# The joints of a four-layer kernel: the next norm beside the products above, the output projections inside the attentions, the masks on GpSimd

## The chip, the cores and the metric

The kernel runs on one core of a Trainium2 chip, as one program. The metric is the device time of one execution in microseconds (us): 4244.41 is the median of three runs of the kernel before.

## What is computed

Four layers on x of 2048 tokens by 512 columns (f32). Each layer normalises x, and adds an attention-like part and a feed-forward part, both taken from the same normalised x:

```python
for attn, ffn in ((L0_attn, L0_ffn), (L1_attn, L1_ffn), (L2_attn, L2_ffn), (L3_attn, L3_ffn)):
    xn = layernorm(x)
    x = x + attn(xn) + ffn(xn)
# L0_attn: q * cumsum(k * v) * sigmoid(g), each a linear map of xn
# L0_ffn:  w = lut[idx] (16 values); down(silu(gate(xn)) * up(xn)), 1376 hidden
# L1_attn: compressed q, k, v of 128; rotary; 8 heads of 16, causal; out 128 -> 512
# L1_ffn:  integer weights, (wq - 128) * scale; 1408 hidden
# L2_attn: as 1 sequence element attends to itself: xn @ Wv.T @ Wo.T
# L2_ffn:  64 experts of 128, 4 per token, and a shared expert of 1024
# L3_attn: rotary, 16 heads of 32, causal; out 512 -> 512
# L3_ffn:  16 heads of 32 with one shared key and value per token, causal
```

## The kernel before

x stays in SBUF as 128 partitions by 4 chunks of 128 columns by 2048 tokens; the tokens are worked in 4 blocks of 512 (`b`). Each stage is a program of its own (an `nc.Block`): PE, ACT, DVE, POOL and SP (which issues DMAs) each get a list of instructions written by hand, semaphores order them across engines, and all engines meet at the program's end. PSUM has 8 banks of 512 columns.

Stages, with the lines that the change touches: `layer0_attention`; `layer0_ffn` (L620), whose gate and up products go by pieces looked up from the table, followed by 16 groups of down products (L684, four per block, 11 products each) which DVE adds to x out of a stash that SP loads back (L727); `layer1_blocks` (L1322), which for each token block takes the norm, projects (L283 with `wp`), rotates queries and keys with the tables in `wave` (loaded on ACT's queue, L1421), and runs the feed-forward with `wf`, integer weights that DVE widens in thirds (L1479); attention 1 (L809), which moves its heads between partitions with DMAs on POOL's queue (`MoveHeads`, L1204 and L1206); `project_out` (L1286), the output projection as a program of its own; `layer2_blocks` (L1671), which combines `wv` and `wo` into `wvo` first, takes the norm, the router (`wr`) and the shared expert (`s_gate`, `s_up`, `s_down`); the experts; layer 3's blocks; attention 3 with both of layer 3's attentions (8 quads of 4 heads); and `project_out` again, which stores the result.

A norm (class `Norm`) is a chain across engines: POOL adds the chunks of x (L189, L191), PE spreads their mean (L205), DVE subtracts it, POOL adds the squares, PE spreads the variance (L216), ACT takes the root, and DVE scales (L259).

In `attention`, a quad is four heads; a step is one tile of 128 keys against a block of up to 512 queries for the four heads of a quad, 40 steps a quad, of which 16 are diagonal. PE's order in a step: four score products with keys `kf` and queries `qf` (L1059; and L1065, which subtracts the running maximum, where heads are 32 wide), products for the maximum of later queries (L1025 and L1027, from `kst` and `qst`, reduced by DVE at L1140), the weighing of the values with the step before's exponentials `expT` (L1079), and the mask of the next step:

```python
for g in range(G):                                      # L1039
    pe.matmul(k.ps[:, g, at:at + P], k.ident_b[:, :], k.maskT_b[:, :],
              start=True, stop=False, skip_group_check=True)
```

ACT takes two exps of 128x1024 a step (L1118), and evacuates finished outputs (L1108). Attention 1 begins with memsets of the padding rows, `qst` and `kst` on POOL (L1127, L1128), `kf` and `qf` on DVE, and SP starts loading after all four. The maxima of a block go from SBUF to HBM and back on SP's queue (`put_max`, L973) before the scores that need them; in front of the first `put_max` stand the loads of `finish.pairs`.

Of the kernel before, what the change touches and what calls it, by code (L numbers as in the profile page):

```python
# [19 lines left out]
P = 128  # L20
T = 2048
# [85 lines left out]
class Core:  # L107


    def __init__(self, nc, ctx, io):  # L110
# [8 lines left out]
        self.mask_b, self.maskT_b = sb("mask_b", [P, P], BF16), sb("maskT_b", [P, P], BF16)  # L119
# [22 lines left out]
class Norm:  # L142


    def __init__(self, core, ctx, layer, buffers=1, into=None, pooled_from=0):
        self.core, self.layer, self.into, self.pooled_from = core, layer, into, pooled_from
        nc = core.nc

        def sb(name, shape):
            return ctx.enter_context(nc.sbuf_tensor(f"{name}{layer}", shape, F32))  # L150

        self.xc = sb("xc", [P, C, TB])
        self.std = sb("std", [P, TB])
        self.rstd = sb("rstd", [P, TB])
        if into is None:
            self.both = [sb(f"xn_{n}_", [P, C, TB]) for n in range(buffers)]
            self.xn = self.both[0]
        self.xs = sb("xs", [P, 2, TB])
        self.sums0 = core.x_summed.base
        core.x_summed.base += 2 * (NB - pooled_from)  # L160
# [139 lines left out]
def setup(core):  # L300

    nc, k = core.nc, core
    with nc.Block() as block:
# [5 lines left out]
        def _(dve):  # L309
# [4 lines left out]
            dve.wait_ge(k.const.sem, 6)  # L314
# [3 lines left out]
        def _(pool):  # L318
            pool.memset(k.ident[:, :], 0.0).then_inc(k.const.sem, 1)
            pool.memset(k.mask_b[:, :], 0.0).then_inc(k.const.sem, 1)  # L320
            pool.memset(k.maskT_b[:, :], 0.0).then_inc(k.const.sem, 1)
            pool.wait_ge(k.const.sem, 3)
# [6 lines left out]
            pool.affine_select(out=k.maskT_b[:, :], in_=k.maskT_b[:, :], compare_op=ALU.is_ge, fill=NEG,  # L329
                               base=0, pattern=[[1, P]], channel_multiplier=-1).then_inc(k.const.sem, 1)  # L330


def layer0(core):
# [12 lines left out]
    with ExitStack() as ctx:  # L346
# [12 lines left out]
        with ExitStack() as inner:  # L359
            layer0_ffn(core, inner, xn, look)  # L360
# [101 lines left out]
def layer0_attention(core, ctx, xn, look):  # L462
# [19 lines left out]
    zero = sb("zero", [P, D])  # L482
# [130 lines left out]
def clear_slots(sp, core, zero, cleared):  # L613

    for n in range(4):
        sp.dma_start(core.io["slots_x"][n * SLOTS // 4:(n + 1) * SLOTS // 4, :].rearrange("(p s) n -> p s n", p=P),
                     zero[:, :].unsqueeze(1).to_broadcast([P, SLOTS // 4 // P, D])).then_inc(cleared.sem, 16)


def layer0_ffn(core, ctx, xn, look):  # L620
# [11 lines left out]
    back = sb("x_back0", [P, 2, C, TB])  # L632
# [18 lines left out]

    with nc.Block() as block:
        @block.sync
        def _(sp):
# [4 lines left out]
            sp.wait_ge(saved.sem, 16 * NB)  # L659
            for b in range(NB):  # L660
# [847 lines left out]

def layers2and3(core):

# [876 lines left out]
```

## Time and profile before

| | us |
|---|---|
| median of 3 runs (lowest, highest) | 4244.41 (4240.63, 4251.92) |
| the profiled execution | 4242.03 |
| its span | 4240.3 |
| mean granted clock of PE in the span | 0.964 |
| PE busy, share of the span | 92% |
| layer 0, down products | 591.9 to 743.2 |
| layer 1, blocks | 746 to 1301.9 |
| attention 1 | 1302.2 to 1624.3 |
| layer 1, output projection | 1626.0 to 1642.9 |
| layer 2, blocks | 1643.1 to 2090 |
| attention 3 | 2815 to 4180 |
| layer 3, output projection | 4180.5 to 4237.9 |

The span is what the hardware profiler recorded of one execution, and the execution's own time is 1.7 us more. Busy time is counted per engine, and a row's bracket tells how long the engine was idle before the group and what released it.

### The profile page before, as it was taken

The numbers are of one execution on the slowest core, as the hardware profiler recorded it, in microseconds if no ns is written. First come the engines' busy times: TensorE is split into PE (matmuls) and PEld (weight loads), VectorE is DVE, ScalarE is ACT, GpSimd is POOL, SyncE is SP. The second block draws the span as 40 slices with busy tenths as digits, with TensorE's granted clock in tenths as the row PEclk, the third lists the DMA queues.
The fourth block names the chain that finished last, engine by engine and source line by source line (L and its number), as shares of the span: only waits on it lengthen the run. The fifth ranks groups of instructions, "written<-read, shape, count | busy, mean of one in ns | idle before, by whom it ended". The sixth has DMA issues, their size and how long they took to land. (4 is left out here: it accounts for less than half of the span.)

```text
span 4240.3 us, 50066 instructions
## 1 busy us (share of the span) xinstructions
PE 3885.4 (92%) x19748; PEld 1630.5 (38%) x19748; DVE 2055.6 (48%) x3982; ACT 1317.7 (31%) x1887; POOL 324.5 (8%) x338
## 2 busy tenths in 40 slices
PE   7999999699996987999988499988899999999998
PEld 3444444344442223444466244432233333333333
DVE  6665530322114763333122366646666666677661
ACT  4456630111111552111022122213344444444442
POOL 1100000100002011222100322100000000000000
PEclk8999999899997998999999699989999999999999
DMA  6010000200001202100299433231021010000001
GB/s 254 9 52 20 19 34 13 106 15 5 10 15 35 35 12 84 38 22 16 99 343 346 158 113 107 90 98 46 24 54 46 24 39 17 24 23 18 24 2 40
DMA packets 132078, 268.19 MB, mean 63 GB/s; under 512 B 19716, under 2 KB 63108, under 8 KB 129632
## 3 DMA queue, kind: packets, MB, share of 16 engines
q1 hardware_dynamic: 108192, 216.16, 15.8%
q0 software_dynamic: 12288, 28.21, 2.2%
q10 hardware_dynamic: 11392, 20.98, 1.3%
q8 instruction: 141, 2.31, 0.2%
q14 instruction: 65, 0.53, 0.0%
HBM read 181.57 MB, written 89.06 MB: 64 GB/s over the span
## 5 line engine op out<-in xcount | busy, mean ns | idle before, releaser
L1140 DVE TENSOR_REDUCE part_max<-ps 128x1 f32<-128x512 f32 (+2 forms) x1600 | 898.1, 603 | 467.1 <-PE ps L1027 460.1
L1118 ACT ACTIVATE expT<-ps 128x1024 f32<-128x1024 f32 (+3 forms) x800 | 673.0, 893 | 930.0 <-PE ps L1065 802.4
L1027 PE MATMUL ps<-kst,qst 128*128 128x512 bf16 (+4 forms) x1600 | 476.7, 360 | 51.9 <-DVE part_max L1140 39.2
L1059 PE MATMUL ps<-qf,kf 32*128 32x512 f32 (+3 forms) x3200 | 411.2, 584 | 21.3 <-ACT expT L1118 17.9
L283 PE MATMUL ps<-xn,wf 128*128 128x512 f32 x832 | 361.9, 596 | 10.7 <-DVE wf L1479 10.7
L283 PE MATMUL ps<-xn_all,w_ring 128*128 128x512 f32 (+1 forms) x704 | 302.4, 592 | 2.8 <-PEq L496 2.8
L1079 PE MATMUL ps<-expT,ones 128*32 128x512 f32 (+3 forms) x2560 | 292.2, 528 | 0.0
L419 ACT ACTIVATE cand<-bit,table,step 128x256 f32<-128x256 int32 x528 | 265.7, 587 | 14.0 <-DVE bit L435 14.0
L283 PE MATMUL ps<-xn_all,wa 128*128 128x512 f32 x512 | 230.5, 612 | 29.0 <-DVE qg L598 19.1
L1027 PEld LDWEIGHTS ps<-kst,qst 128*128 128x128 bf16 (+1 forms) x1600 | 133.9, 99 | 312.7 <-DVE part_max L1140 232.5
L283 PEld LDWEIGHTS ps<-xn,wf 128*128 128x128 f32 x832 | 158.8, 192 | 208.2 <-issue 197.3
L283 PEld LDWEIGHTS ps<-xn_all,w_ring 128*128 128x128 f32 (+1 forms) x704 | 132.1, 188 | 173.0 <-issue 173.0
L1025 PE MATMUL ps<-mask_b,ident_b 128*128 128x128 bf16 x640 | 146.8, 233 | 55.4 <-DMA qst<-q_p 32.2
L1025 PEld LDWEIGHTS ps<-mask_b,ident_b 128*128 128x128 bf16 x640 | 61.1, 97 | 344.2 <-DVE part_max L1140 250.0
L1059 PEld LDWEIGHTS ps<-qf,kf 32*128 32x128 f32 x3200 | 126.6, 185 | 121.2 <-issue 54.5
L453 DVE COPY_PREDICATED cand<-bits,cand 128x1024 f32<-128x1024 int32 (+2 forms) x198 | 166.6, 841 | 9.5
L283 PEld LDWEIGHTS ps<-xn_all,wa 128*128 128x128 f32 x512 | 100.5, 197 | 158.1 <-issue 136.5
L1485 DVE SCALAR_TENSOR_TENSOR h<-ps,s_hid,sg 128x512 f32<-128x512 f32 x44 | 33.0, 751 | 258.1 <-PE ps L283 258.1
L283 PE MATMUL ps<-h,wf 128*128 128x512 f32 x352 | 152.6, 593 | 1.2 <-issue 1.0
L1079 PE MATMUL ps<-expT,v_all 128*32 128x512 f32 (+3 forms) x1280 | 150.1, 541 | 0.0
L1079 PE MATMUL ps<-expT,v_one 128*32 128x512 f32 (+3 forms) x1280 | 150.0, 541 | 0.0
L1079 PEld LDWEIGHTS ps<-expT,ones 128*32 128x32 f32 x2560 | 82.6, 110 | 151.7 <-issue 146.2
(260 smaller groups left out, 4271.8 us busy)
## 6 DMA issues: line engine op xcount, KB each, us to landing
w_exp<-in_L_we SPq DMA_DIRECT2D x64, 768.0 KB, 5.2
slots_x<-zero SPq DMA_DIRECT2D x4, 4096.0 KB, 26.7
xe<-slots_x SPq DMA_DIRECT2D x64, 256.0 KB, 7.7
slots_y<-ye ACTq DMA_DIRECT2D x64, 256.0 KB, 6.6
qst<-q_p SPq DMA_DIRECT2D x128, 128.0 KB, 3.0
q_p<-halves SPq DMA_DIRECT2D x36, 256.0 KB, 2.9
idx<-in_L_idx SPq DMA_DIRECT2D x66, 128.0 KB, 2.0
wf<-in_L_wq SPq DMA_DIRECT2D x3, 2816.0 KB, 15.4
```

The source lines that it names most:

```text
L283: m = pe.matmul(out, weights(c), moving(c), start=c == 0, stop=c == chunks - 1)
L419: m = act.activation(self.cand[:, n % 2, q, :], self.bit0[:, n % 2, :], ACT.Identity, bias=self.table[:, 2 * q:2 * q + 1], scale=self.step ...
L453: dve.copy_predicated(self.cand[:, p, 0::stride, :], self.bits[:, p, q, :].unsqueeze(1).to_broadcast([P, n_out, PIECE]), self.cand[:, p, s ...
L1025: pe.matmul(k.ps[:, bank, width - P:width], k.ident_b[:, :], k.mask_b[:, :], start=True, stop=False, skip_group_check=True)
L1027: pe.matmul(k.ps[:, bank, 0:width], qst[0:K_M, b % 2, g, i * P:(i + 1) * P], kst[0:K_M, keys, 0 if quads[u].shared else g, c * TB:c * TB + ...
L1059: m = pe.matmul(k.ps[:, g, cols], kf[at:at + K_S, keys, j * P:(j + 1) * P], qf[at:at + K_S, slot, cols], start=not diagonal, stop=not whol ...
L1079: m = pe.matmul(k.ps[32 * g:32 * g + 32, 4 + n, cols], stationary, expT[:, s % 2, g, cols], start=j == 0, stop=j == TPB * (qb + 1) - 1, sk ...
L1118: act.activation(expT[:, s % 2, heads, span(s)], k.ps[:, heads, span(s)], ACT.Exp, scale=scale).then_inc(exp_done.sem, 1)
L1140: dve.tensor_reduce(part_max[:, b % 2, TPB * g + i, c:c + 1], k.ps[:, bank, 0:width], X_AXIS, ALU.max).then_inc(max_emptied.sem, 1)
L1485: dve.scalar_tensor_tensor(h[:, j, :], k.ps[:, grp.bank(g + 1), :], s_hid[:, 1, j:j + 1], sg[:, j % 2, :], ALU.mult, ALU.mult).then_inc(k. ...
```

## The change

1. **Setup** drops the tile `maskT_b` and its two POOL instructions. The zero tile that clears `slots_x` is half as wide, so the DMA writes runs of 1 KB.
2. **layer0_ffn**: the stash is loaded back into memory of `xn`, once the last gate or up product has been taken; the down products go round six banks; the norm of layer 1's first token block stands between the down products; layer 1's `wp` is loaded there too.
3. **layer1_blocks** starts with the projections. Its ACT and DVE wait for the small weights first, and `wave` is issued by ACT after that.
4. **Attention 1**: the memsets are split, and written as f32 words; the parts that the first block doesn't need come second, and SP and PE wait for those later (`ready_more`).
5. **Masks**, in both attentions: no mask in the score products. POOL zeroes the diagonal 128x128 of `expT` with `affine_select`, two heads at a time, and the weighing waits for both (`cut`).
6. **Output projections** run inside the attention programs (class `Out`, a ring of four banks). In attention 1 also the product of wv and wo and the norm of layer 2's first block; `wv`, `wo`, `wr` and `br` join `finish.pairs`. The head moves are issued one pair a step.
7. **layer2_blocks** loads `s_gate` and `s_up` in four column chunks of 512 KB each, with one wait a chunk.

The core of the diff:

```diff
 def layer0_ffn(core, ctx, xn, look, next_norm, next_w):
-    back = sb("x_back0", [P, 2, C, TB])
+    back = [xn[:, n, :].rearrange("p (c n) -> p c n", c=C) for n in range(2)]
+    next_norm.borrow(xn[:, 2:4, :])
+    def down_bank(i):
+        return 2 + i % 6
@@ SP @@
+            grp.wait_filled(sp, 0, LAST - 1)
...
+                if b == 1:
+                    load(sp, k, [(next_w[:, :, :, :], k.io["L1_w"])], first=True)
@@ PE, ahead of the down products of (b, oc) @@
+                    if (b, oc) == (1, 2):
+                        next_norm.tensor_mean(pe, 0)
+                    if (b, oc) == (2, 1):
+                        next_norm.tensor_var(pe, 0)
@@ layer1_blocks, PE, ACT, DVE @@
-            norm.tensor_mean(pe, 0)
-            norm.tensor_var(pe, 0)
-            pe.wait_ge(k.loaded.sem, k.loaded.base)
+            pe.wait_ge(k.loaded_first.sem, k.loaded_first.base)
-            norm.scalar(act, 0)
+            act.wait_ge(k.loaded.sem, k.loaded.base)
-            norm.vector(dve, 0)
+            dve.wait_ge(k.loaded.sem, k.loaded.base)
@@ attention, SP and PE @@
+                if not whole:
+                    sp.wait_ge(ready_more.sem, NMORE)
                 fetch_keys_halves(0, slice(TB, T))
...
+                        if b == 1 and not whole:
+                            pe.wait_ge(ready_more.sem, NMORE)
...
-                def masks(s):
...
-                                      qf[at:at + K_S, slot, cols], start=not diagonal, stop=not whole,
+                                      qf[at:at + K_S, slot, cols], start=True, stop=not whole,
...
+                    if s in diagonal_steps:
+                        pe.wait_ge(cut.sem, 2 * diagonal_steps.index(s) + 2)
...
+                finish.tensor(pe, evacuated, NBLOCKS)
@@ attention, POOL @@
-                    pool.memset(qst[64:128, :, :, :], 0.0).then_inc(ready.sem, 1)
-                    pool.memset(kst[64:128, :, :, :], 0.0).then_inc(ready.sem, 1)
-                finish.gpsimd(pool, o_raw, evacuated, NBLOCKS)
+                    pool.memset(kst[64:128, 0, :, 0:TB].bitcast(F32), 0.0).then_inc(ready.sem, 1)
+                    pool.memset(qst[64:128, :, :, :].bitcast(F32), 0.0).then_inc(ready.sem, 1)
+                    pool.memset(kst[64:128, 0, :, TB:T].bitcast(F32), 0.0).then_inc(ready_more.sem, 1)
+                    pool.memset(kst[64:128, 1, :, :].bitcast(F32), 0.0).then_inc(ready_more.sem, 1)
+                for s in range(NS):
+                    for pair in range(2 if s in diagonal_steps else 0):
+                        e = expT[:, s % 2, 2 * pair:2 * pair + 2, span(s).start:span(s).start + P]
+                        pool.wait_ge(exp_done.sem, 2 * s + pair + 1)
+                        pool.affine_select(out=e, in_=e, compare_op=ALU.is_ge, fill=0.0, base=0,
+                                           pattern=[[0, 2], [1, P]], channel_multiplier=-1).then_inc(cut.sem, 1)
+                    for g in range(G):
+                        if s - 1 - g in last_step:
+                            finish.gpsimd(pool, last_step.index(s - 1 - g), g, o_raw, evacuated)
...
+                finish.close(pool, NBLOCKS)
+                finish.pool(pool)
@@ MoveHeads, after the last weighing, on PE @@
+    def tensor(self, pe, evacuated, blocks):
+        pe.wait_ge(self.core.loaded.sem, self.core.loaded.base)
+        for b in range(NB):
+            if b == 2:
+                self.norm.tensor_mean(pe, 0)
+                pe.wait_ge(evacuated.sem, blocks)
+                self.combine(pe, 0)
+            if b == 3:
+                self.norm.tensor_var(pe, 0)
+            pe.wait_ge(self.divided.sem, b + 1)
+            for oc in range(C):
+                self.out.group(pe, b, oc)
+        self.combine(pe, 2)
@@ KeepHeads, on PE @@
+        pe.wait_ge(self.taken.sem, NB * C)
+        for b in range(NB):
+            for oc in range(C):
+                self.out.group(pe, b, oc)
@@ layer2_blocks, SP @@
+            for n in range(4):
+                cols = slice(n * HC, (n + 1) * HC)
+                for w, src in ((s_gate, "L2_sg"), (s_up, "L2_su")):
+                    sp.dma_start(w[:, :, cols], io[src][:, :, cols]).then_inc(shared_in[n].sem, 16)
```

How PE's order moves, at three places. The first is the end of layer 0 and the start of layer 1. Before, the two passes of the norm (`mean_w`, L205 and L216) come after the last down products (`w_down`), in the next program, ahead of the projections with `wp`:

```order
L684 MATMUL ps<-h,w_down 128x512 x7
L684 MATMUL ps<-x,w_down 128x512 x4
L652 UNCONDITIONAL_BRANCH
L1377 UNCONDITIONAL_BRANCH
L205 MATMUL ps<-xs,mean_w 128x512
L216 MATMUL ps<-xn_1,mean_w 128x512
L283 MATMUL ps<-xn_1,wp 128x512 x12
```

and now they stand between the down products, and the next program starts with the projections:

```order
L717 MATMUL ps<-x,w_down 128x512 x4
L224 MATMUL ps<-xn_all,mean_w 128x512
L717 MATMUL ps<-h,w_down 128x512 x7
...
L717 MATMUL ps<-x,w_down 128x512 x4
L235 MATMUL ps<-xn_1,mean_w 128x512
...
L717 MATMUL ps<-x,w_down 128x512 x4
L679 UNCONDITIONAL_BRANCH
L1522 UNCONDITIONAL_BRANCH
L302 MATMUL ps<-xn_1,wp 128x512 x12
```

The second is the end of attention 1, from the last weighing with `v_pad`, over the output projection (`w_out`), the passes of the norm and the product of `wo` and `wv`, to the router (`wr`). Before, with two program ends (the branches) on the way:

```order
L1079 MATMUL ps<-expT,v_pad 32x128 x4
L916 UNCONDITIONAL_BRANCH
L1302 UNCONDITIONAL_BRANCH
L283 MATMUL ps<-o_c,w_out 128x512 x16
L1291 UNCONDITIONAL_BRANCH
L1701 UNCONDITIONAL_BRANCH
L205 MATMUL ps<-xs,mean_w 128x512
L283 MATMUL ps<-wo,wv 128x512 x8
L216 MATMUL ps<-xn_2,mean_w 128x512
L283 MATMUL ps<-wo,wv 128x512 x8
L283 MATMUL ps<-wr,xn_2 128x64 x16
```

and now with one, and with the norm and the product between the projections:

```order
L1117 MATMUL ps<-expT,v_pad 32x128 x4
L302 MATMUL ps<-o_c,w_out 128x512 x8
L224 MATMUL ps<-xsearly,mean_w 128x512
L302 MATMUL ps<-wo,wv 128x512 x8
L302 MATMUL ps<-o_c,w_out 128x512 x4
L235 MATMUL ps<-v_pad,mean_w 128x512
L302 MATMUL ps<-o_c,w_out 128x512 x4
L302 MATMUL ps<-wo,wv 128x512 x8
L960 UNCONDITIONAL_BRANCH
L1827 UNCONDITIONAL_BRANCH
L302 MATMUL ps<-wr,v_pad 128x64 x16
```

The third is the end of attention 3. Before, the last diagonal step has the mask (`maskT_b`) ahead of its score, and the projection comes in a program of its own:

```order
L1040 MATMUL ps<-maskT_b,ident_b 128x128 x4
L1059 MATMUL ps<-qf,kf 128x128 x4
L1065 MATMUL ps<-m_row,ones_b 128x128 x4
L1079 MATMUL ps<-expT,v_one 32x256 x4
L1079 MATMUL ps<-expT,ones 32x128 x4
L916 UNCONDITIONAL_BRANCH
L1302 UNCONDITIONAL_BRANCH
L283 MATMUL ps<-o_kept,w_out 128x512 x64
```

and now the mask is gone and the projection follows the last weighing directly:

```order
L1095 MATMUL ps<-qf,kf 128x128 x4
L1101 MATMUL ps<-m_row,ones_b 128x128 x4
L1117 MATMUL ps<-expT,v_one 32x256 x4
L1117 MATMUL ps<-expT,ones 32x128 x4
L302 MATMUL ps<-o_kept,w_out 128x512 x64
L960 UNCONDITIONAL_BRANCH
```

## Rows read from the trace of the kernel before

**Rows 1.** The page, busy time, share and instructions of each engine.

```profile
PE 3885.4 (92%) x19748; PEld 1630.5 (38%) x19748; DVE 2055.6 (48%) x3982; ACT 1317.7 (31%) x1887; POOL 324.5 (8%) x338
```

**Rows 2.** Table by stretch: window length, busy PE PEld DVE ACT POOL, clock, DMA, GB/s.

```profile
3050.00:4130.00 1080.00, 1047.98 (x9464) 348.35 (x9460) 735.38 (x1298) 475.71 (x567) 0.00 (x0) 1.00 0.10 27
```

**Rows 3.** Timeline of a diagonal step of attention 3: start, busy, instruction, idle before.

```profile
3421.00 1.94 ACT L1118 ACTIVATE expT<-ps 128x1024 f32<-128x1024 f32 x2 [2.45 <-PE ps L1065]
...
3423.73 0.39 PE L1040 MATMUL ps<-maskT_b,ident_b 128*128 128x128 bf16 x4
...
3424.04 0.93 PE L1059 MATMUL ps<-qf,kf 32*128 32x384 f32 x8
...
3425.60 1.07 PE L1079 MATMUL ps<-expT,v_all 128*32 128x512 f32 x8
```

**Rows 4.** Groups by line over the whole span: busy, mean ns, idle before.

```profile
L1040 PE MATMUL ps<-maskT_b,ident_b 128*128 128x128 bf16 x640 | 63.1, 222 | 5.8 <-ACT expT L1118 5.7
```

**Rows 5.** Timeline near the end of attention 3, a step without maxima.

```profile
4164.23 1.94 ACT L1118 ACTIVATE expT<-ps 128x1024 f32<-128x1024 f32 x2 [1.78 <-PE ps L1065]
...
4167.57 1.07 PE L1079 MATMUL ps<-expT,v_one 128*32 128x512 f32 x8
```

**Rows 6.** Timelines of POOL and DVE in setup, layer 0 and the start of layer 1.

```profile
1.56 0.29 POOL L323 TENSOR_SCALAR_AFFINE_SELECT ident<-ident 128x128 f32<-128x128 f32 x1 [0.24 <-POOL maskT_b L321]
...
30.52 2.59 DVE L259 TENSOR_TENSOR xn_all<-xc,rstd 128x2048 f32<-128x2048 f32 x1
...
31.04 3.19 POOL L191 TENSOR_TENSOR xs<-xs 128x512 f32<-128x512 f32 x1
...
748.54 1.26 POOL L191 TENSOR_TENSOR xs<-xs 128x512 f32<-128x512 f32 x1
```

**Rows 7.** Timeline at the joint of layers 0 and 1, PE and DVE.

```profile
743.26 2.48 DVE L727 TENSOR_TENSOR x<-x_back,ps 128x512 f32<-128x512 f32 x4 [35.31 <-PE ps L684]
...
768.58 12.99 PE L283 MATMUL ps<-xn,wp 128*128 128x512 f32 x24 [6.49 <-DVE xn L259]
...
788.75 9.08 DVE L1479 TENSOR_SCALAR wf<-wf 128x5632 f32<-128x5632 int32 x3
...
794.89 5.49 PE L283 MATMUL ps<-xn,wf 128*128 128x512 f32 x6 [10.72 <-DVE wf L1479]
```

**Rows 8.** Tile wave in layer 1, landing times, one transfer for each token block.

```profile
DMA to landing us min/median/max: 4.4/4.4/12.1
```

**Rows 9.** Tile wf at the start of layer 1, its three raw transfers.

```profile
DMA to landing us min/median/max: 9.2/15.4/22.3
```

**Rows 10.** Timeline at the start of attention 1, POOL and PE.

```profile
1305.61 13.75 POOL L1128 MEMSET kst<- 64x16384 bf16 x1
...
1324.92 0.27 PE L1025 MATMUL ps<-mask_b,ident_b 128*128 128x128 bf16 x1 [23.83 <-DMA qst<-q_p]
...
1344.54 2.09 PE L1059 MATMUL ps<-qf,kf 32*128 32x512 f32 x8
```

**Rows 11.** DMA issues, 1643 to 1650 us: KB each, median us to landing.

```profile
wo<-in_L_wo SPq DMA_DIRECT2D x1, 1024.0 KB, 9.9
```

**Rows 12.** Timeline from attention 1's end to layer 2's shared expert.

```profile
1614.15 0.60 ACT L1108 ACTIVATE o_raw<-ps 128x512 f32<-128x512 f32 x1 [0.55 <-PE ps L1079]
...
1620.19 3.37 DVE L1221 RECIPROCAL rec<-s_c 128x256 f32<-128x256 f32 x2 [43.73 <-DMA s_c<-o_raw]
...
1643.16 2.33 POOL L189 TENSOR_TENSOR xs<-x 128x1024 f32<-128x1024 f32 x1 [24.31 <-POOLq L1291]
...
1654.43 8.66 PE L283 MATMUL ps<-wo,wv 128*128 128x512 f32 x16 [4.67 <-DMA wo<-in_L_wo]
...
1676.92 3.60 PE L283 MATMUL ps<-xn,s_gate 128*128 128x512 f32 x8
```

**Rows 13.** Timeline of the last projection, PE and DVE.

```profile
4180.52 56.59 PE L283 MATMUL ps<-o_kept,w_out 128*128 128x512 f32 x128 [6.26 <-PEq L916]
...
4233.72 0.75 DVE L1317 SCALAR_TENSOR_TENSOR x<-ps,b_out,x 128x512 f32<-128x512 f32 x1 [2.68 <-PE ps L283]
```

More of the change, by code:

```diff
@@ L1161, in take @@
                     dve.memset(free_note[:, 0:1], 0.0).then_inc(max_emptied.sem, 1)
+                LATER = 3 if whole else 3 + G - 1
                 if whole:
@@ L1266, in vector, with tensor, scalar, pool @@
         dve.tensor_tensor(xs, xs, o, ALU.add).then_inc(self.taken.sem, 1)
-def layer1(core):
-    nc, k, io = core.nc, core, core.io
-    with ExitStack() as ctx:
+    def tensor(self, pe, evacuated, blocks):
+        pe.wait_ge(self.core.loaded.sem, self.core.loaded.base)
+        pe.wait_ge(self.taken.sem, NB * C)
+        for b in range(NB):
+            for oc in range(C):
+                self.out.group(pe, b, oc)
+    def scalar(self, act):
+        pass
+    def pool(self, pool):
+        pass
@@ new lines, in first_adds, with last_adds, sync @@
+    def first_adds(self, dve):
+        pass
+    def last_adds(self, dve):
+        dve.wait_ge(self.taken.sem, 2 * NB * C)
+        for b in range(NB):
+            self.out.add(dve, b)
+    def sync(self, sp):
+        k = self.core
+        for b in range(NB):
+            for oc in range(C):
+                sp.wait_ge(self.out.joined.sem, C * b + oc + 1)
+                sp.dma_start(self.result.rearrange("(c p) t -> p c t", p=P)[:, oc, b * TB:(b + 1) * TB],
+                             k.x[:, oc, b * TB:(b + 1) * TB]).then_inc(k.stored.sem, 16)
+        sp.wait_ge(k.stored.sem, k.stored.base + 16 * NB * C)
@@ new lines, in layer1 @@
+def layer1(core, ctx, norm, wp):
+    nc, k, io = core.nc, core, core.io
+    v_pad = ctx.enter_context(nc.sbuf_tensor("v1_pad", [P, TT, 8, 32], F32))
+    wr, br = (ctx.enter_context(nc.sbuf_tensor("wr", [P, C, EXPERTS], F32)),
+              ctx.enter_context(nc.sbuf_tensor("br", [P, EXPERTS], F32)))
+    with ExitStack() as inner:
+        layer1_blocks(core, inner, v_pad, norm, wp)
+    free = v_pad[:, :, :, :].rearrange("p (a t) h d -> p a (t h d)", a=2)
+    xn, wvo = (free[:, n, :].rearrange("p (c n) -> p c n", c=C) for n in range(2))
+    next_norm = Norm(core, ctx, 2, placed=False, first=xn)
+    next_norm.count_sums()
+    with ExitStack() as inner:
@@ L1339, in layer1_blocks @@
     widened = Tally(nc, ctx, "widened")
-    norm = Norm(core, ctx, 1)
+    norm.place(ctx)
     split = Halves(core, ctx, "1", 2)
@@ L1499, in _ @@
         def _(pool):
-            for b in range(NB):
+            for b in range(1, NB):
                 norm.pool_x(pool, b)
@@ L2295, in program @@
         setup(core)
-        for n, layer in enumerate((layer0, layer1, layers2and3)):
-            if start <= n < upto:
-                layer(core)
-        if upto < 3:
-            dump(core)
-def dump(core):
-    nc, k = core.nc, core
-    with nc.Block() as block:
-        @block.sync
-        def _(sp):
-            sp.dma_start(k.io["out"].rearrange("(c p) t -> p c t", p=P), k.x[:, :, :]).then_inc(k.stored.sem, 16)
-            sp.wait_ge(k.stored.sem, k.stored.base + 16)
+        slots = [ctx.enter_context(nc.sbuf_tensor(name, [P, TOPK, TT], dt))
+                 for name, dt in (("slot_in", I32), ("slot_out", I32), ("share", F32))]
+        sent = Tally(nc, ctx, "sent")
+        with ExitStack() as inner:
+            wp = inner.enter_context(nc.sbuf_tensor("wp1", [P, 3, C, P], F32))
+            norm = Norm(core, inner, 1, placed=False)
+            layer0(core, norm, wp)
+            made = layer1(core, inner, norm, wp)
+            layer2(core, inner, slots, sent, *made)
+        with ExitStack() as inner:
+            experts(core, inner, sent)
+        layer3(core, slots[1], slots[2])
 def columns(v):
```

317 lines of the change are left out of this document (165 added, 152 removed).

## The prediction, made before the change was run

> **What bounds the kernel now.** The page's busy shares come first: TensorE (PE) works 92% of the span, VectorE (DVE) 48%, ScalarE (ACT) 31%, GpSimd (POOL) 8% [rows 1]. So a change pays either by taking work off PE or by closing one of the holes that make up the other 8%. The table by stretch shows the long attention of layer 3 as PE's: from 3050 to 4130 us PE is busy for 1047.98 of 1080 us at the full granted clock (1.00), and POOL not at all [rows 2]. Taking work off PE shortens that stretch nearly one for one, as long as whatever takes the work over comes in time. The holes lie where one program ends and the next begins, and the timelines of four such joints show them.
>
> **1. The masks leave PE.** In a diagonal step PE first writes the mask into PSUM with four products: they begin at 3423.73 and the score products at 3424.04, so they hold PE for 0.31 us [rows 3]. There are 640 such products [rows 4], which is 160 diagonal steps; 160 x 0.315 = 50.4 us. PE stands still for 3% of the stretch [rows 2], and in attention 1, with a lighter score, DVE holds it oftener, so that 5% of the saving may go into such waits: I take **-48**, with bounds of -40 and -51.
>
> POOL takes the masks over. It must zero the diagonal of the exponentials, two pieces of 128x2x128 a step, between an exp's end and the products that weigh the values with it. The nearest price is its select on 128x128 in f32 at setup, 0.29 us [rows 6]; twice the columns make 0.58 (an estimate, call it D). The two exps of a step are 0.97 us apart (1.94 for two), so the second cut ends D = 0.58 behind the second exp, or 2D - 0.97 behind it once D is over 0.97. How long there is: the exps end at 3421.00 + 1.94 = 3422.94 and the weighing begins at 3425.60, since PE meanwhile does products for the running maximum and the next score; without the masks 0.31 of that goes, and 2.34 us is left [rows 3]. Where no maxima are left, near the end, it is 4167.57 - 4166.17 - 0.32 = 1.08 [rows 5]. Both hide 0.58, so the cuts cost **0**. If DVE slows POOL, the trace has one price for it: the sum of two squares takes 3.19 us beside DVE's multiply of two SBUF operands and 1.26 later [rows 6], a factor of 2.5. Then D is 1.47 and the second cut ends 1.97 behind the exp, still within 2.34; only the steps that have no maxima, 12 at most by the program's order, lose 0.9 each, some 10 us. DVE's work in this attention is mostly a reduction of one PSUM operand, unlike that multiply, so I take 0.58.
>
> The Trainium skill, "GPSIMD Engine Reference", section "Key points", speaks against this part: GpSimd shares its SBUF interfaces with VectorE and contends with instructions that have two SBUF inputs. The 2.5 fold row agrees with it. By that rule alone the sum would be some 10 us less.
>
> **2. Joint of layers 0 and 1.** The last add of layer 0 ends at 743.26 + 2.48 = 745.74, but the first projection starts only at 768.58, as the norm of block 0 comes between; the feed-forward products start at 794.89, when DVE has rotated the queries and widened two thirds of the integer weights [rows 7]. The norm now runs beside layer 0's down products. Its four mean and variance passes still cost PE some 1.7 us (eight passes over 512 columns take 3.60 [rows 12]), so the program starts near 747.5 and the projections end near 761 instead of 781.57. DVE's rotation, however, needs the table `wave`. Before, ACT issued it after the norm; now it waits for the small weights and issues it near 753, right behind the three raw transfers. `wave` lands 4.4 us after its issue at best and 12.1 at worst [rows 8], and the raw thirds take up to 22.3 [rows 9], to about 772. I take 769.5, in the queue behind most of the raw bytes. From there 7.2 us of rotation (781.57 to 788.75) and two widenings of 3.03 [rows 7] lead to 782.8: **-12**. If `wave` lands at 757, the rotation ends at 768.2 behind the projections' 761, but the second third, at its median of 15.4 [rows 9], is there by 765, and the products start at 772.2 to 774: at most -22.7. If it lands behind all three: -10.
>
> **3. Start of attention 1.** POOL's memset of kst takes 13.75 us for 16384 columns, 0.84 ns each; qst's before it has a quarter as many, and PE starts at 1324.92, behind both [rows 10]. Split and taken as f32 words, 3072 words stand ahead of the start: 2.6 us in place of 17.2, and a little for the queue, so PE may start 14.4 us earlier. The scores, though, wait until the first maxima have gone to HBM and back on SP's queue, and now 2.3 MB for layer 2 stand in that queue ahead of them (wo alone, 1 MB, takes 9.9 us from issue to landing [rows 11]). I let 7.5 of the 14.4 go there: **-7**, bounds -5 (all 9 us of those bytes) and -14.4.
>
> **4. Attention 1 to the experts' layer.** Now the last evacuation starts at 1614.15 and the shared expert's first products at 1676.92, 62.8 us later [rows 12]. Between them lie the landing of the moved heads (1620.19), a program of output projections, a boundary, POOL's sums (1643.16), the wait for wo (to 1654.43), the product of wo and wv in two halves of 8 to 8.7 and the router [rows 12]. In the new order, in us behind 1614.15: heads landed 6.1; POOL's sums of 2.33 and 1.26 [rows 12, 6] until 9.8; mean on PE 10.8; first half of the combine at full rate 17.7; four projections at 3.4 a block until 21.1; variance 22.0; four more 25.4; second half 32.3; its copy and a boundary 33.4; router and transposes, which took 5.3 before the first gate product, and the masks on POOL: 39.7. The first two blocks' projections fit in the first 6 us. The gate weights' first chunks, 1 MB, are there 5.3 us behind the boundary by the pace of [rows 11], and are needed 6.2 behind it: no wait. 62.8 - 39.7: **-23**. Bounds: -15, if DVE's adds or a chunk of the gate weights hold PE, and -25.
>
> **5. The end.** PE waits 6.26 us at a boundary before the last projection and needs 56.59 us for 16 groups, held by DVE's adds and banks [rows 13]. Inside attention 3 it starts at once, about 4174.2, and 16 groups at 3.43 to 3.54 end near 4229 to 4231 in place of 4237.1: **-8** (7 to 8.5).
>
> **6. What costs nothing.** Dropped setup instructions; slots_x cleared in runs of half the length (the transfer is longer, but the queue it delays, for the index pieces, has about 17 us to spare); the stash loaded into xn's memory once the last gate product has read it, 30 us ahead of the add that needs it; six banks in a ring. LATER puts layer 1's reciprocals three steps on, behind moves spread over four steps, with nothing waiting for them inside the attention. If these covers were gone, each would cost at most a transfer's 4 to 7 us.
>
> **The sum**: -48 - 12 - 7 - 23 - 8 = -98 against the profiled execution's 4242.03, so **4144 us** (this execution stands 2.4 us below the median of 4244.41). With all bounds together it is -77 to -122, or 4165 to 4120.
>
> **The rivals.** (a) `wave` is served between the raw transfers, and joint 1 gives -22.7: 4133. For it: the two come from different queues (ACT and SP), and the transfers that it met before cost it 12.1 at worst [rows 8]. The Trainium skill, "DMA: Bandwidth & Descriptors", section "Queues, rings and completion order", has each engine take turns between queues by packets; no row here shows the two together. (b) DVE holds the attentions, and half of the masks' gain is lost: -98 + 24, or 4168. For it: DVE is busy for 735.38 of the 1080 us in [rows 2]; against it: PE's 97%. (c) The cuts come late and the masks give nothing: at D = 1.8 the second cut ends 2.63 behind the exp, 0.29 over the slack, or 46 us of 160 steps: 4192. (d) **Slower**: one cut costs twice the contended price, D = 2.94, as it would where a select over two runs that lie 512 columns apart goes at half the rate of a dense one and DVE is in its way as well. The second ends 4.91 behind the exp, 2.57 over the slack, and 160 x 2.57 = 411 against 98 gained: about 4555. It decides from D = 1.96, where the excess of 0.61 a step eats all 98. Against it: POOL has nothing else to do there (0.00 [rows 2]). (e) The gains come to nothing, with D close to 1.96.
>
> **How the numbers follow.** Chances: forecast 0.62, (a) 0.17, (b) 0.09, (c) 0.06, (d) 0.05, (e) 0.01. The range from 4118 to 4170 holds the forecast with its bounds, (a) and (b). About 0.3% (12.7 us) is what a measurement of this kernel can tell from no change; faster is 0.62 + 0.17 + 0.09 + 0.06 = 0.94, the same 0.01, slower 0.05.
>
> **What would show it.** Right: POOL's cuts at 0.4 to 0.7 us and no idle time of PE that the weighing puts down to them; diagonal steps of attention 3 shorter by about 0.31 us; feed-forward products of layer 1 near 783; wave landing near 769; the first score of attention 1 about 35 us behind that program's start in place of 42 (1344.54 less 1305.61, and 3.4 for qst's memset [rows 10]); 40 us from the last evacuation to the gate products; last products about 55 us behind the last weighing. Wrong: cuts over 1.65 us, PE idle before the weighing, a new wait of the gate products for their chunks, or scores that wait for maxima as long as the memsets took.

## The result and the profile after

The changed kernel takes 4183.59 us (median of four runs, 4177.07 to 4189.73) where the kernel before took 4246.32 beside it: a ratio of 0.9852, with a 95% interval from 0.9832 to 0.9872. It is faster by 1.5%, as forecast in sign, but by 63 us in place of 98, and outside the range of 4118 to 4170. The profiled execution took 4183.97 us, 58.1 less than that of the kernel before.

On the page, PE is still the busiest engine, and POOL has taken over 320 cuts of 0.41 us each:

```profile
PE 3824.9 (91%) x18934; PEld 1588.0 (38%) x19108; DVE 2053.8 (49%) x3985; ACT 1318.2 (32%) x1887; POOL 443.3 (11%) x658
...
L1173 POOL TENSOR_SCALAR_AFFINE_SELECT expT<-expT 128x256 f32<-128x256 f32 x320 | 129.0, 409 | 1559.5 <-ACT expT L1155 1556.4
```

Anchors that stand in both traces (the starts of the evacuations of `o_raw`, and the first products of a stage) give the 58 us term by term:

| term | forecast | measured | from |
|---|---|---|---|
| masks off PE, both attentions | -48 | -22.9 | first masks-on-PE run below against the changed kernel |
| other changes inside the attentions | 0 | +4.4 | the same run against the kernel before |
| joint of layers 0 and 1 | -12 | -7.8 | 787.11 against 794.89 [rows 7] |
| start of attention 1 | -7 | -9.1 | first score 1327.41 against 1344.54 [rows 10], less the 8.1 that it starts earlier |
| attention 1 to the first gate product | -23 | -18.1 | 44.7 us against 62.8 [rows 12] |
| the end | -8 | -7.7 | 58.3 us from the last evacuation to the span's end, against 66.0 |
| the rest (the experts' weights stream, layer 3) | 0 | +3 | what is left |

Each term is read from one trace of either kernel. In three later runs that leave attention 3 as it is in the changed kernel (e2, e3 and e9 below) it takes 1277.4, 1282.0 and 1278.6 us where the trace after has 1278.3, so a term of a few us is no firmer than that.

The timeline of a diagonal step in attention 3, with the first score of two neighbours. The columns are start, busy time, instruction, and idle time before it:

```profile
3540.18 0.41 POOL L1173 TENSOR_SCALAR_AFFINE_SELECT expT<-expT 128x256 f32<-128x256 f32 x1 [0.51 <-ACT expT L1155]
...
3540.52 0.49 PE L1076 MATMUL ps<-kst,qst 128*128 128x256 bf16 x2
...
3540.94 0.31 PEld L1095 LDWEIGHTS ps<-qf,kf 32*128 32x128 f32 x8 [0.32 <-issue]
3540.94 0.93 PE L1095 MATMUL ps<-qf,kf 32*128 32x384 f32 x8
...
3549.57 0.39 PE L1076 MATMUL ps<-kst,qst 128*128 128x512 bf16 x1 [0.21 <-DVE part_max L1192]
```

The cut ends at 3540.59, long before the weighing that needs it, so POOL was in time. But the score's first weights load at 3540.94, together with its first product, and PE's weight loader (PEld) had been idle for 0.32 us: between the last product of a maximum and the score stands a gap. And in the narrowest step, the product at 3549.57 waits for DVE.

The joint of layers 0 and 1:

```profile
746.83 2.48 DVE L763 TENSOR_TENSOR x<-xn_all,ps 128x512 f32<-128x512 f32 x4 [29.72 <-PE ps L717]
...
749.97 10.56 PE L302 MATMUL ps<-xn,wp 128*128 128x512 f32 x24 [3.18 <-PEq L679]
...
752.34 1.38 SPq L1515 DMA_DIRECT2D wf<-in_L_wq  x3
...
754.47 0.69 ACTq L1565 DMA_DIRECT2D wave<-in_L_wave  x1
...
774.07 0.69 DVE L1603 TENSOR_TENSOR mixed<-plain,wave 128x512 f32<-128x512 f32 x1 [22.16 <-DMA wave<-in_L_wave]
...
780.97 9.09 DVE L1623 TENSOR_SCALAR wf<-wf 128x5632 f32<-128x5632 int32 x3
...
787.11 13.19 PE L302 MATMUL ps<-xn,wf 128*128 128x512 f32 x24 [23.96 <-DVE wf L1623]
```

`wave` is issued at 754.47, behind the raw weights, and DVE's rotation waits for it until 774.07, 4.6 us later than forecast (1.9 of them because the down products begin at 593.8 for 591.9). The projections were done by 760.5.

The start of attention 1, and its end up to the shared expert:

```profile
1294.09 0.95 POOL L1165 MEMSET kst<- 64x1024 f32 x1 [160.50 <-POOLq L1504]
...
1302.33 0.26 PE L1074 MATMUL ps<-mask_b,ident_b 128*128 128x128 bf16 x1 [9.31 <-DMA qst<-q_p]
...
1318.51 0.32 SPq L1020 DMA_DIRECT2D m_rows<-m_sb  x1
...
1327.41 2.09 PE L1095 MATMUL ps<-qf,kf 32*128 32x512 f32 x8 [5.25 <-DMA qf<-m_rows]
...
1594.48 0.60 ACT L1145 ACTIVATE o_raw<-ps 128x512 f32<-128x512 f32 x1 [1.19 <-PE ps L1117]
...
1605.88 8.19 PE L302 MATMUL ps<-wo,wv 128*128 128x512 f32 x16
...
1621.64 7.03 PE L302 MATMUL ps<-wo,wv 128*128 128x512 f32 x16
...
1630.49 5.66 PE L302 MATMUL ps<-wr,v_pad 128*128 128x64 f32 x32 [1.83 <-POOL earlier L1705]
...
1639.15 3.60 PE L302 MATMUL ps<-v_pad,s_gate 128*128 128x512 f32 x8
```

PE starts 8.2 us behind POOL's first memset in place of 22.8 [rows 10, with the 3.44 of the memset before it], but the first score waits 5.25 us for the maxima on their way to HBM and back. At the other end the steps come in the order forecast, each 1 to 2 us later, and the router's products take 5.66 us where they took 3.76; the granted clock of the stretch from 1629 to 1640 us was 0.69, and 0.86 while the first half of the combine ran (8.19 us, where the second takes 7.03).

The last projection follows the last weighing at once:

```profile
4123.84 55.20 PE L302 MATMUL ps<-o_kept,w_out 128*128 128x512 f32 x128
```

### The profile page after: what moved, and what is told of

It is laid out like the page before. It is cut to its first block and busy times, and to the rows that moved or that the text cites. A ratio compares the mean times of both kernels' runs of the same rounds, so it can differ in the third digit from the quotient of the medians.

```text
span 4182.3 us, 49081 instructions
## 1 busy us (share of the span) xinstructions
PE 3824.9 (91%) x18934; PEld 1588.0 (38%) x19108; DVE 2053.8 (49%) x3985; ACT 1318.2 (32%) x1887; POOL 443.3 (11%) x658
## 5 line engine op out<-in xcount | busy, mean ns | idle before, releaser
L1076 PE MATMUL ps<-kst,qst 128*128 128x512 bf16 (+7 forms) x1426 | 435.7, 359 | 59.0 <-DVE part_max L1192 42.7
L1173 POOL TENSOR_SCALAR_AFFINE_SELECT expT<-expT 128x256 f32<-128x256 f32 x320 | 129.0, 409 | 1559.5 <-ACT expT L1155 1556.4
L1076 PEld LDWEIGHTS ps<-kst,qst 128*128 128x128 bf16 (+1 forms) x1600 | 135.2, 99 | 326.3 <-DVE part_max L1192 248.9
```

The costliest lines, as they stand in the source:

```text
L1076: pe.matmul(k.ps[:, bank, 0:width], qst[0:K_M, b % 2, g, i * P:(i + 1) * P], kst[0:K_M, keys, 0 if quads[u].shared else g, c * TB:c * TB + ...
L1173: pool.affine_select(out=e, in_=e, compare_op=ALU.is_ge, fill=0.0, base=0, pattern=[[0, 2], [1, P]], channel_multiplier=-1).then_inc(cut.s ...
```

## The experiments

Theory A, formed from the trace after: a mask's products held PE for 0.315 us from start to start, but 0.10 of this is a changeover to the score, which the score pays with or without the mask; and of the true 0.21 a part goes into waits for DVE. The expectation of e4 takes it for a changeover between products of bf16 and f32; the rows under e7 show that it is another. The rivals are named in each expectation. "Attention 3" below is the time from its first evacuation to its last, and "attention 1" likewise.

**Masks on PE again (e1).** Part 5 alone undone:

```diff
+                def masks(s):
...
-                        pe.wait_ge(cut.sem, 2 * diagonal_steps.index(s) + 2)
...
+                    if s + 1 < NS:
+                        masks(s + 1)
...
-                        pool.affine_select(out=e, in_=e, compare_op=ALU.is_ge, fill=0.0, base=0,
...
```

> The changed kernel with part 5 alone undone: masks on PE again, no cuts on POOL. Theory A (the masks' part gained only some 18 us, 15.5 of them in attention 3): from the first to the last evacuation of attention 3 1294 us as before in place of 1278, the whole 16 to 19 us slower than the changed kernel. Rival B (the masks gained the 48 forecast, and another part of the change lost 30 of it in the attentions): 40 us or more slower than the changed kernel, and attention 3 longer than it was before the change.

Measured: 4205.01 us, 21.4 above the changed kernel. Attention 3 takes 1295.8 us against 1278.3 (and 1293.8 before the change), attention 1 244.8 against 239.4 (242.4 before). So A holds in the attentions (the whole lies 2 us above its 16 to 19): the masks' part gained 17.5 and 5.4, some 23 us in place of 48, and no other part of the change lost 30. What the others lost in the attentions is 2.4 and 2.0. The granted clock moves about 1.7 us between the two figures, and leaves their sum: it was 0.997 here against 0.999 in attention 3, and 0.986 against 0.979 in attention 1. PE's waits in attention 3, with the masks on PE (total, times, longest):

```profile
PE ps L1080 <- DVE part_max L1202: 30.0, 70, 1.8
PE ps L1078 <- DVE part_max L1202: 12.8, 22, 1.2
```

and without them, from the trace of e2, which has the attentions of the changed kernel (the trace after lacks 174 of the products of L1076, and this one none):

```profile
PE ps L1076 <- DVE part_max L1192: 30.4, 76, 1.8
PE ps L1074 <- DVE part_max L1192: 14.3, 30, 1.2
```

So only some 2 us more are put down to DVE's reductions without the masks, of 6 that PE is idle longer in all (63.1 us against 57.3).

**One mask product of four (e7).** Against e1:

```diff
-                    for g in range(G):
+                    for g in range(1):
                         pe.matmul(k.ps[:, g, at:at + P], k.ident_b[:, :], k.maskT_b[:, :],
```

> Masks on PE, but one product of the four in each diagonal step (three of the four heads keep their scores above the diagonal). Theory A (four products of 0.053 us and a changeover of 0.10 that doesn't depend on their number): the score products begin 0.15 to 0.16 us behind the mask, in place of 0.31 to 0.32. Rival C (all of the 0.315 is the products', 0.079 each): 0.08.

The same step with four mask products (e1) and with one:

```profile
3554.95 0.39 PE L1091 MATMUL ps<-maskT_b,ident_b 128*128 128x128 bf16 x4
3555.27 0.93 PE L1109 MATMUL ps<-qf,kf 32*128 32x384 f32 x8
```

```profile
3590.20 0.22 PE L1091 MATMUL ps<-maskT_b,ident_b 128*128 128x128 bf16 x1
3590.35 0.93 PE L1109 MATMUL ps<-qf,kf 32*128 32x384 f32 x8
```

0.32 with four, 0.15 with one: three products account for 0.17, or 0.057 each, and 0.10 stay whatever their number. Rival C falls. Attention 3 takes 1287.6 us and the whole 4191.57 in its one run, both between e1 and the changed kernel. The product of a maximum before the score shows the same in the changed kernel: two of 256 and 512 columns from 3540.52 and the score at 3540.94 take 0.42, while in e1 the first mask product follows two of the same kind in 0.33 (3554.62 to 3554.95).

What changes over is not the type of the numbers but the shape of the weights, which a row gives behind the names (rows*columns). The scores, the subtraction of the running maximum and the weighing run as four products side by side, on 32*128, 3*128 or 128*32 weights; masks, products of a maximum and the transpose of the maxima (L1058) have 128*128, or 128*16, for themselves. From the trace of e2:

```profile
3575.47 0.38 PE L1076 MATMUL ps<-kst,qst 128*128 128x512 bf16 x1
3575.68 0.27 PE L1058 MATMUL ps<-ident,neg_max 128*16 128x128 f32 x1
3575.89 1.14 PE L1095 MATMUL ps<-qf,kf 32*128 32x512 f32 x8
3576.85 0.40 PE L1101 MATMUL ps<-m_row,ones_b 3*128 3x512 bf16 x4
3577.18 0.23 PE L1074 MATMUL ps<-mask_b,ident_b 128*128 128x128 bf16 x1
```

The first pair goes from bf16 to f32 and keeps the shape: 0.21 us for 512 columns, as between two bf16 products. The second pair keeps f32 and changes the shape: 0.21 for 128 columns, where the same transpose takes 0.11 ahead of a bf16 product of 128*128 (3627.69 to 3627.80 in the kernel before). The last pair keeps bf16 and changes the shape: 0.33 for 512 columns, 0.02 of it the four starts. In the whole of attention 3 of this trace, some 290 products of 3*128 ahead of one of 128*128, both bf16, take 0.095 more than their columns at the pace of 128*128 products; the products of 128*128 in bf16 ahead of the transpose in f32 take 0.002 to 0.014 more, where PE did not wait. So the 0.10 holds, under another name.

**Half of DVE's reductions, with and without masks (e5, e6).**

```diff
-  dve.tensor_reduce(part_max[:, b % 2, TPB * g + i, c:c + 1], k.ps[:, bank, 0:width],
+  dve.tensor_reduce(part_max[:, b % 2, TPB * g + i, c:c + 1], k.ps[:, bank, 0:width // 2 if whole else width],
```

> The changed kernel with DVE's reductions in attention 3 over the first half of their columns alone (the maximum leaves out the other half), so that DVE is no bound there. To be read against the next run. Theory A (a mask's true price on PE is 0.21 us, since 0.10 of the 0.315 is a changeover that the score pays without it, and DVE's waits took the rest): from the first to the last evacuation of attention 3 it is 25 to 28 us shorter than the next run, where with whole reductions the same pair differs by 17.5. Rival B (DVE takes nothing of the masks' gain): 16 to 19 us. Rival C (the mask's price is the whole 0.315): 38 us or more.

> The same half reductions in attention 3, with the masks on PE again and no cuts. All theories: shorter than 1296 us from the first to the last evacuation of attention 3, by what PE waited for DVE there; A, B and C differ in how far the run before it lies below this one (25 to 28, 16 to 19, 38 or more).

Attention 3 without masks on PE, by stretch (length, then busy time of PE, PEld, DVE, ACT, POOL, the clock, DMA's share, GB/s), and with them:

```profile
2837.02:4074.42 1237.40, 1170.01 (x10382) 368.62 (x10551) 581.35 (x1500) 560.00 (x663) 99.32 (x248) 1.00 0.11 29
```

```profile
2841.39:4101.28 1259.89, 1198.92 (x10869) 402.02 (x11047) 580.68 (x1500) 559.91 (x663) 0.00 (x0) 1.00 0.11 28
```

The pair differs by 22.5 us, between the 25 of A and the 19 of B, where the pair with whole reductions differs by 17.5. So neither A nor B has the size: DVE took some 5 us of the masks' gain, or 7, as 1.7 of the 17.5 is the granted clock (1.000 in both of these runs). Of the 124 diagonal steps between the two evacuations, at 0.315 us each, 39.1 us were forecast; 12.4 are the changeover (0.10 each), 5 DVE, 17.5 came, and the last 4 are not accounted for. Each of the two kernels was run once (4134.47 and 4161.27 us). They show something larger by the way: with DVE's busy time down from 846 to 581 us, attention 3 is 36 to 41 us shorter. PE's 97% did not mean that DVE was out of its way.

**No cuts (e8).** POOL's selects and the wait for them are left out:

> The changed kernel without POOL's cuts and without the wait for them, and no masks on PE either (the weighing then takes keys above the diagonal along). Theory A (the cuts are hidden): attentions 1 and 3 within 2 us of the changed kernel's 239.4 and 1278.3. Rival B (the cuts hold the weighing or slow DVE and ACT): shorter by 10 us or more.

Attention 1 takes 237.7 us against 239.4, attention 3 1276.7 against 1278.3. The two differences are no more than the scatter of unchanged attentions, so the cuts are hidden, as forecast; the whole is 4176.51 us in its one run. DVE's busy time in attention 3 is 846 us with and without them. POOL's contention with DVE, which the prediction weighed with a factor of 2.5, hardly came up: one cut takes 0.41 us where 0.58 was estimated, and as much in the 226 that run beside a reduction alone as in the 54 that run beside nothing on DVE. Four run beside the add of two SBUF operands at L1404, and they take 0.41 to 0.76. The Trainium skill, "GPSIMD Engine Reference", section "Key points", limits that contention to instructions in a 2-port mode or with two SBUF operands; DVE's reductions here read one PSUM operand, and this trace agrees, with its 0.41 and 0.76.

**Products of the maximum by a step's width (e4).**

```diff
-        rate = max([0.0] + [(turn_item[b] + 1 - done) / max(1, first_step[b] - 2 - s)
+        rate = max([0.0] + [(turn_item[b] + 1 - done) / max(room[s], sum(room[s:first_step[b] - 2]))
...
-        n = min(NI - done, int(np.ceil(rate)))
+        n = min(NI - done, int(np.ceil(rate * room[s])))
```

(`room[s]` is the mean width, in tiles, of a step and the one before it.)

> The products for the maximum, and so DVE's reductions, are dealt out by the width of a step: 2 or 3 in the narrow diagonal steps and 5 in the wide ones, in place of 4 in each. Theory A (in the narrow steps PE waits for DVE, and part of the masks' gain goes there): the idle time of PE ahead of products of the maximum that is put down to DVE falls, and attentions 1 and 3 together are 8 to 16 us shorter. Rival B (the rest of the masks' gain was never there, since all of it is the changeover between products of bf16 and f32): within 3 us.

A miss for both: 4274.0 us, slower than the kernel before, and attention 3 1376.5 us, 98 longer. The waits of PE there:

```profile
PE ps L1078 <- DVE part_max L1194: 78.5, 116, 1.6
PE ps L1076 <- DVE part_max L1194: 44.1, 66, 1.6
```

123 us in place of 45. With five products in a wide step three of them stand in a row, and in attention 3 they share two banks: the third waits until DVE has reduced the first. Of 160 products that stand third in a row 157 waited for DVE, 109 us in all; in e2, with the old order, only 50 stand third. The balance over the steps was not what held PE; the two banks are. In attention 1, with three banks, the same edit shows no loss, and no gain either: 237.6 us, where e2 has 237.9.

**Products spread out (e10).** So the four of a step were placed 2, 1, 1:

```diff
-                    if s > 0:
+                    if s > 0 and whole:
+                        between = (middle + end) // 2
+                        weigh(s - 1, (0,))
+                        for n in range(middle, between):
+                            max_item(n)
+                        middle = between
+                        weigh(s - 1, (1,))
...
```

> In attention 3 alone, the four products for the maximum of a step stand 2, 1 and 1 between the score, the two halves of the weighing and the next score, in place of 2 and 2; DVE's work is the same. Theory A (PE waits for DVE where two of them follow two others, as there are two banks): the idle time of PE in front of them that is put down to DVE falls from some 47 us by 10 or more, and attention 3 is 10 to 25 us shorter than 1278. Rival B (DVE's own work in a step sets its length where PE waits): within 4 us.

A miss again: 4230.98 us, attention 3 1329.8, 51 longer. The weighing's two halves with a product of the maximum between them:

```profile
3601.86 1.06 PE L1118 MATMUL ps<-expT,v_one 128*32 128x512 f32 x8
...
3602.86 0.23 PE L1074 MATMUL ps<-mask_b,ident_b 128*128 128x128 bf16 x1
...
3602.93 0.38 PE L1076 MATMUL ps<-kst,qst 128*128 128x512 bf16 x1
...
3603.24 1.06 PE L1118 MATMUL ps<-expT,ones 128*32 128x512 f32 x8
```

The first half holds PE for 1.00 us up to the product of the maximum that follows it, where it holds it for 0.88 up to the second half in the changed kernel (3538.60 to 3539.48), and the way back costs its 0.10 as well. The waits for DVE did not fall as A said: 21.4 and 16.1 us are put down to it in front of the products of the maximum, and 11.3 in front of weighing and scores, where this trace lacks some of those products; together 49 in place of 45. Each of some 300 steps with such products has two changeovers more: at 0.2 us that is 60, near the 51 that were lost. The changeover's price is found here from the other side.

**Three waits at the joints (e2, e3, e9).** `wave` issued ahead of the wait for the small weights:

```diff
                 act.dma_start(wave[:, :, :], io["L1_wave"][:, :, bass.ds(b * TB, TB)]).then_inc(wave_in.sem, 16)
+                act.wait_ge(k.loaded.sem, k.loaded.base)
...
-            act.wait_ge(k.loaded.sem, k.loaded.base)
             each_block(act, body)
```

> ACT issues wave at the start of layer 1's program and waits for the small weights behind that. Theory A (wave stands behind the 8.4 MB of raw weights and sets the start of the feed-forward products): wave lands by 757, the products start near 774 to 775 in place of 787.1, now held by the second raw third and two widenings, and the whole is 11 to 13 us faster than the changed kernel. Rival B (the raw thirds set the start): the products stay within 3 us of 787.

```profile
751.72 0.69 ACTq L1565 DMA_DIRECT2D wave<-in_L_wave  x1
...
758.24 0.69 DVE L1603 TENSOR_TENSOR mixed<-plain,wave 128x512 f32<-128x512 f32 x1 [4.50 <-ACT plain L1569]
...
771.28 6.08 DVE L1623 TENSOR_SCALAR wf<-wf 128x5632 f32<-128x5632 int32 x2
...
777.42 12.89 PE L302 MATMUL ps<-xn,wf 128*128 128x512 f32 x23 [10.72 <-DVE wf L1623]
```

4171.1 us, 12.5 less. This execution reached the joint 1.9 us later, and the products start 25.6 us behind PE's first projection (751.83) in place of 37.1: 11.5 gained. `wave` alone lands in 4.6 us. A holds.

`wv`, `wo`, `wr` and `br` behind the second block's maxima:

```diff
-                load(sp, core, finish.pairs)
+                load(sp, core, finish.pairs[:2])
...
+                    if b == 1:
+                        load(sp, core, finish.pairs[2:])
```

> wv, wo, wr and br are loaded behind the second block's maxima. Theory A (they delay the first maxima's way to HBM by 5 us): that store lands 1.5 to 2 us after its issue in place of 6.5, the first score of attention 1 comes 31 to 32 us... that is 4 to 5 us nearer to POOL's first memset than the 33.3 of the changed kernel, and the whole is 4 to 5 us faster. Rival B (the maxima themselves are late, because the second block's queries hold PE): under 1.5 us.

```profile
1293.71 0.95 POOL L1167 MEMSET kst<- 64x1024 f32 x1 [160.50 <-POOLq L1506]
...
1318.35 0.33 SPq L1020 DMA_DIRECT2D m_rows<-m_sb  x1
...
1321.98 2.09 PE L1097 MATMUL ps<-qf,kf 32*128 32x512 f32 x8
```

The first score comes 28.3 us behind POOL's first memset in place of 33.3, and the store of the maxima lands in 1.3 us instead of 6.6. The mechanism is A's, with its 5 us at this place. That the whole gains them is not shown: 4182.51 us is within the scatter of the changed kernel, and the profiled execution lost 3.7 us in attention 3, where its granted clock was 0.995 against 0.999.

The edits of e2 and e3 together, with two small ones: PE's wait for the routing masks stands at the routing products, and attention 1's reciprocals come one step earlier (LATER is the number of steps by which they follow a block's last):

```diff
-            pe.wait_ge(route.made.sem, 4)
@@ the routing products @@
+        pe.wait_ge(self.made.sem, 4)
-                LATER = 3 if whole else 3 + G - 1
+                LATER = 3 if whole else 1 + G
```

> The changed kernel with four edits, each read in its own stage: wave issued first; wv, wo, wr and br loaded behind the second block's maxima; PE's wait for the routing masks moved from the start of layer 2's program to the routing products that read them; layer 1's reciprocals one step earlier. Theory A (each wait was on the path): feed-forward products of layer 1 10 to 12 us sooner behind their program's start, first score of attention 1 5 us sooner, the first gate product 0.9 to 4 us sooner behind the last evacuation of attention 1 than the 44.7 of the changed kernel (4 if the router's products ran at the lower clock because of that wait), the sixth block of attention 1 1 to 2 us shorter than its 26.8; together 17 to 23 us faster than the changed kernel. Rival B (time gained at a joint is given back by the next transfer): under 12 us in all.

4160.85 us, 0.9791 of the kernel before (0.9774 to 0.9807), and 22.7 below the changed kernel: the fastest here but for e5, which leaves out half of each maximum (4134.47 in its one run).

```profile
1580.54 0.60 ACT L1147 ACTIVATE o_raw<-ps 128x512 f32<-128x512 f32 x1 [1.19 <-PE ps L1119]
...
1614.14 5.42 PE L302 MATMUL ps<-wr,v_pad 128*128 128x64 f32 x32 [1.09 <-PEq L960]
...
1622.76 3.61 PE L302 MATMUL ps<-v_pad,s_gate 128*128 128x512 f32 x8
```

The sum is as A said, and it comes from the first two edits: the feed-forward products start 25.6 us behind the first projection in place of 37.1, the first score 28.4 behind the first memset in place of 33.3. The other two gain little. From the last evacuation to the first gate product it is 42.2 us in place of 44.7, but e4, e5 and e8, which have this part as in the changed kernel, take 42.9 to 43.0, so the edit's own share is 0.8 at most. The wait for the routing masks (1.83 us on POOL in the changed kernel) is gone, and 1.09 are left at the program's boundary; the router's products still take 5.42 us, so that wait was not the cause of the lower clock there; the cause stays open. The sixth block of attention 1 takes 26.1 us in place of 26.8, where 1 to 2 less were expected; and the 26.8 were at a granted clock of 0.94, while e8, at 1.00, takes 26.3.

## Why the prediction missed

- **Masks: the term was mis-sized, by 25 of the 35 to 40 us that the sum was off.** "Begin at 3423.73 and the score products at 3424.04, so they hold PE for 0.31 us" took the distance between two starts for what goes when the first is taken out. One third of it was the changeover to the score, which stays: e7 shows 0.10 that doesn't depend on the number of mask products, e5 and e6 show 22.5 us for 124 steps. The 5% that the sum allowed for waits of DVE were 5 to 7 us of 39 in attention 3, and some 4 there stay open. Rival (b), that DVE takes half, named the right size by luck: its cause holds only those 5 to 7, and its total of 4168 was missed too.
- **POOL's side of the masks was right**: cuts of 0.41 us, hidden (e8). Rivals (c) and (d) are out.
- **Part 6 had one miss.** LATER was costed at nothing, "with nothing waiting for them inside the attention". In the sixth block of attention 1 the reciprocals of 1.74 us fall into the narrowest steps, in front of the reductions. The changed kernel's timeline there:

```profile
1499.05 1.74 DVE L1309 RECIPROCAL rec<-s_c 128x256 f32<-128x256 f32 x1
...
1501.39 0.39 PE L1076 MATMUL ps<-kst,qst 96*128 96x512 bf16 x1 [1.19 <-DVE part_max L1192]
...
1502.64 1.74 DVE L1309 RECIPROCAL rec<-s_c 128x256 f32<-128x256 f32 x1
...
1504.98 0.39 PE L1076 MATMUL ps<-kst,qst 96*128 96x512 bf16 x1 [1.39 <-DVE part_max L1192]
```

  PE waits 1.19 and 1.39 us, and the block takes 26.8 us in place of 24.6 (27.0 in e1, which has the masks on PE as before and the full clock). One step earlier, in e9, is not early enough: PE still waits 0.42, 1.41 and 0.38 us for DVE there.
- **Joint of layers 0 and 1**: `wave` did set the start, as forecast, but it landed at 774.1 for 769.5, after most of the raw bytes but not queued behind them. From 758.4 to 772.7 us 256 pieces of `wave` (2 KB, 0.10 us each) start beside 232 pieces of the raw weights (22.5 KB, 0.88 us each), nearly one for one; 90 of the raw pieces had started before, 62 started after. The Trainium skill, "DMA: Bandwidth & Descriptors", section "Queues, rings and completion order", has the engines take turns between queues by packets, and this trace agrees. So rival (a) had the turns right and their price wrong: a small transfer that takes turns with a large one waits for one large piece at each turn.
- **Start of attention 1**: 9.1 for 7. PE starts 14.5 us earlier behind the first memset (14.4 forecast), and some 5 of them, for 7.5, are given back to the weights on SP's queue (e3).
- **Attention 1 to layer 2**: right in its order, 5 us short. 1.2 is the first half of the combine at a lower clock, in this trace and not in e4, e5 and e8; 3.3 the router's products and transposes, 8.66 us at a granted clock of 0.61 where the kernel before took 5.34 at 1.00.
- **The end**: -7.7 for -8.

## What to carry to other kernels

When an instruction is taken out of a row, its price is not the distance from its start to the next start: part of it may be a changeover that its neighbours then pay. Count the changes of shape (whole products against four in tiles of 32 rows or columns) in a loop's order before more work is spread over it; a better spread that adds changeovers can lose. And before moving a small load, look at which bulk transfer is issued between it and the time that it is needed.

## What the runs showed of the hardware

- A change of shape on PE, between 128*128 weights and four products side by side on 32*128, 3*128 or 128*32, costs 0.09 to 0.10 us at the full granted clock, there and back (1.00 against 0.88 us for the same eight products), whether or not the type changes with it. A change from bf16 to f32 alone costs 0.002 to 0.014 (attention 3 of e2).
- Weight loads run ahead of their products within a shape, mostly by 0.05 to 0.43 us in attention 3 of e2, from bf16 to f32 too; at a change of shape they start with their product, as at 3540.94. The Trainium skill, "TensorE: Matmul & The Clock Gate", section "Architectural detail: the array is 16× 32×32, not 1× 128×128", says that PE can pull weight loads ahead of products under way; at this place the trace shows no load ahead.
- POOL's memset goes by elements, not bytes: 3.51 us for 64x4096 of f32 (L1168, after) and 3.51 for 64x4096 of bf16 (L1127, before).
- A 512 KB load in pieces of 2 KB took 19.5 us beside 8.4 MB in pieces of 22.5 KB on another queue, and 4.6 ahead of them.
